# Layer one's projection cut in halves on TensorE, with ScalarE's and VectorE's orders changed to match

### What is the reference?

```python
def L0(x, W, a, beta, mask):             # x: 64 x 128 x 256
    h = einsum('bnc,cf->bnf', x, W)      # projection
    s1, s2 = h @ a1, h @ a2              # two numbers for each node
    e = leaky_relu(s1[:, :, None] + s2[:, None, :], 0.2) * mask
    att = softmax(e, axis=2)
    return elu(att @ h + beta * h)
h = maximum(layernorm(x), 0.0)
x = x + L0(h, L0_gnn_W, L0_gnn_a, L0_gnn_beta, adj)
h = maximum(layernorm(x), 0.0)           # layers 1, 2 and 3 follow, unchanged
```

### What does the change do?

TensorE does the first half of the projection of g+1 (graphs 0 and 1) before the scores and the second half after them; the token transposes of g+2 go between. ScalarE takes `take_probT(g)` and `elu_exp(g-1)` ahead of `take_scores(g+1)`, evacuates the projection in two halves around the exponentials, and normalizes last. VectorE takes the maxima of g+1 ahead of elu of g-1. The diff has the three programs in this order.

```diff
-            def project(g, p):
+            def project(g, p, half):
...
-                for b in range(GB):
+                for b in (2 * half, 2 * half + 1):
...
             def body(g, p):
                 if exists(g + 1):
                     token_rows(g + 1, 1 - p)
-                if exists(g + 2):
-                    turn_tokens(g + 2, p)
...
                 turn_probs(pe, g)
                 if exists(g + 1):
+                    project(g + 1, 1 - p, 0)
                     scores(g + 1)
-                    project(g + 1, 1 - p)
+                if exists(g + 2):
+                    turn_tokens(g + 2, p)
+                if exists(g + 1):
+                    project(g + 1, 1 - p, 1)
                 attend(pe, g, p)
...
             def body(g, p):
                 if exists(g + 1):
                     take_rows(g + 1)
+                take_probT(act, g)
+                if not isinstance(g, int) or g > 0:
+                    elu_exp(act, g - 1)
+                if exists(g + 1):
+                    take_scores(g + 1)
                 if exists(g + 2):
                     take_hT(g + 2, p)
                 if exists(g + 1):
-                    take_scores(g + 1)
-                if not isinstance(g, int) or g > 0:
-                    elu_exp(act, g - 1)
-                take_probT(act, g)
+                    take_hw(g + 1, 1 - p, (0,))
+                    probs(g + 1)
+                    take_hw(g + 1, 1 - p, (1,))
                 if exists(g + 3):
                     norm(g + 3, 1 - p)
                 elif g + 3 - G < 2:
                     next_norm(g + 3 - G)
-                if exists(g + 1):
-                    take_hw(g + 1, 1 - p)
-                    probs(g + 1)
...
                 if exists(g + 1):
                     mask_scores(g + 1)
+                    maxima(g + 1)
                 if not isinstance(g, int) or g > 0:
                     elu(dve, g - 1)
-                if exists(g + 1):
-                    maxima(g + 1)
-                if not isinstance(g, int) or g > 0:
                     residual(dve, g - 1)
                 combine(dve, g, p)
```

More of the change, by code:

```diff
@@ L413, in tensor_program @@
             scores(0)
-            project(0, 0)
+            project(0, 0, 0)
+            project(0, 0, 1)
             turn_tokens(1, 1)
@@ L444, in take_scores, with take_hw @@
                 act.mul(leak[:].rearrange("p a b -> p (a b)"), pS[:], 0.2).then_inc(leak_ready, 1)
-            def take_hw(g, p):
+            def take_hw(g, p, halves):
                 need(act, o_ready, (g - 1) * 2)
                 need(act, bhw_ready, g - 1)
-                for k in range(2):
+                for k in halves:
                     act.wait_ge(w_ready, g * 2 + k + 1)
@@ L512, in scalar_program @@
             take_hT(1, 1)
-            take_hw(0, 0)
+            take_hw(0, 0, (0, 1))
             take_weights()
```

### What did one profiled run look like?

One profiled execution on the slowest core, in us unless ns is written; L12 is line 12 of the kernel. 1 busy time (PEld: TensorE's weight loads), 2 busy tenths in 40 slices (PEclk: granted clock), 3 DMA queues, 4 the chain that ended last, 5 costly groups with the idle time before them and its releaser, 6 DMA issues.

```text
span 1440.7 us, 27904 instructions
## 1 busy us (share of the span) xinstructions
PE 1400.9 (97%) x9653; PEld 1191.8 (83%) x9653; DVE 1072.9 (74%) x2017; ACT 977.4 (68%) x1826; POOL 472.7 (33%) x495
## 2 busy tenths in 40 slices
PE   7999999999999999999999999999998999999998
PEld 5666689888888888888888888888887888888887
DVE  4899878865666766757766667657568898898896
ACT  5888876555655665656566565666557888888886
POOL 2699888700000100100000001001014665656554
PEclk9999999999999999999999999999999999999999
DMA  9100000000000000000000000000000000000001
GB/s 315 38 0 0 0 1 0 1 1 0 1 0 1 0 0 0 0 0 0 0 0 0 0 0 0 0 0 1 1 1 9 23 22 29 22 22 29 22 22 38
DMA packets 23088, 21.66 MB, mean 15 GB/s; under 512 B 3328, under 2 KB 22144, under 8 KB 23040
## 3 DMA queue, kind: packets, MB, share of 16 engines
q1 hardware_dynamic: 23040, 21.05, 4.5%
HBM read 12.66 MB, written 8.39 MB: 15 GB/s over the span
## 4 chain that ended last, share of the span: by engine, by line
PE 60%; issue 15%; POOL 14%; DVE 7%; ACT 2%; DMA 1%; POOLq 1%; DVEq 0%; SPq 0%; ACTq 0%
PE l_pH L978 18%; PE l_pR L978 18%; PE l_pZ L978 9%; POOL l_logit L1588 7%; PE l_pT L1020 6%; PE l_pT L988 3%; POOL x_stream L1607 2%; PE l_pW L363 2%; POOL rstd L148 1%; DVE l_stats L127 1%; POOL l_low L530 1%; DVE x_stream L837 1%; PE l_pT L1003 1%; DVE l_yT_lo L808 1%; PE l_pS L346 1%
## 5 line engine op out<-in xcount | busy, mean ns | idle before, releaser
L145 POOL TENSOR_TENSOR l_ve<-l_mv,eps 128x4 f32<-128x4 f32 x32 | 15.9, 497 | 749.1 <-DVE l_mv L137 749.0
L1192 DVE TENSOR_TENSOR l_aT_lo<-l_pT,l_aT_hi 128x512 fp32r<-128x512 f32 x94 | 63.6, 690 | 120.8 <-ACT l_aT_hi L1108 120.8
L1588 POOL TENSOR_TENSOR l_logit<-l_logit,l_top 128x512 f32<-128x512 f32 x124 | 127.7, 1040 | 58.1 <-DVE l_top L1641 51.7
L1636 DVE TENSOR_TENSOR l_logit<-l_pS,mask 128x512 f32<-128x512 f32 x128 | 84.7, 683 | 41.4 <-PE l_pS L1375 41.3
L1200 DVE TENSOR_TENSOR l_d<-l_hv,l_hT 128x1024 f32<-128x1024 f32 x48 | 59.2, 1234 | 74.4 <-ACT l_hv L1118 73.9
L1118 ACT ACTIVATE l_hv<-l_pH,bh 128x512 f32<-128x512 f32 x96 | 66.2, 689 | 68.2 <-PE l_pH L978 68.2
L1124 ACT ACTIVATE l_hT_hi<-l_hT 128x512 fp32r<-128x512 f32 x64 | 39.5, 633 | 103.3 <-DVE l_hT L1208 103.3
L1522 ACT ACTIVATE l_prob<-l_logit 128x512 f32<-128x512 f32 x128 | 80.5, 630 | 30.6 <-POOL l_logit L1588 27.2
L1020 PEld LDWEIGHTS l_pT<-adjT,l_nat 128*128 128x128 f32 x752 | 90.0, 191 | 7.0 <-issue 4.5
L1108 ACT ACTIVATE l_aT_hi<-l_pT 128x512 fp32r<-128x512 f32 x94 | 54.2, 592 | 59.6 <-PE l_pT L1020 59.6
L1020 PE MATMUL l_pT<-adjT,l_nat 128*128 128x128 f32 x752 | 92.1, 275 | 1.4 <-DVE l_hT_lo L1185 1.4
(11 more groups left out here) (259 smaller groups left out, 4560.6 us busy)
## 6 DMA issues: line engine op xcount, KB each, us to landing
x_stream<-in_x SPq DMA_DIRECT2D x16, 512.0 KB, 8.8
out<-x_stream SPq DMA_DIRECT2D x32, 256.0 KB, 2.2
l_raw_w<-in_L_gnn_w_w SPq DMA_DIRECT2D x3, 512.0 KB, 6.0
l_raw_u<-in_L_gnn_u_w SPq DMA_DIRECT2D x2, 256.0 KB, 7.0
l_u<-in_L_gnn_a SPq DMA_DIRECT2D x1, 256.0 KB, 4.7
W<-in_L_gnn_W SPq DMA_DIRECT2D x1, 256.0 KB, 5.8
l_L_gnn_weight<-in_L_gnn_weight SPq DMA_DIRECT2D x1, 256.0 KB, 8.9
l_L_gnn_Wq<-in_L_gnn_Wq SPq DMA_DIRECT2D x1, 256.0 KB, 5.9
```

The lines of the kernel that those rows point to most:

```text
L1192: dve.tensor_tensor(aT[1][:, k, :], pT[k][:], aT[0][:, k, :].bitcast(F32), ALU.subtract).then_inc(a_lo_ready, 1)
L1588: pool.tensor_tensor(logit[:, r], logit[:, r], bcast(top[:, r], N), ALU.subtract).then_inc(shifted, 1)
L1636: dve.tensor_tensor(logit[:, r], pS[r][:].rearrange("p (m n) -> p m n", n=N), bcast_mid(c.mask[:], M), ALU.add).then_inc(masked, 1)
```

### What were the times without the change?

| what | value |
|---|---|
| median of 3 runs | 1438.95 us (1438.0 to 1439.0) |
| the profiled execution: its time, its span | 1442.46 us, 1440.7 us |
| busy, whole span: PE, DVE, ACT, POOL | 97%, 74%, 68%, 33% |
| busy in the 30 us from 130 to 160 us: PE, DVE, ACT, POOL | 27.98, 29.66, 25.87, 28.12 us |
| first instruction of combine (L284) starts at | 113.91, 124.40, 134.65, 145.12, 155.28 us |
| mean of one, 70 to 160 us: leak (L444), leaky (L564), mask (L568), maxima (L572) | 597, 682, 692, 678 ns |
| ScalarE's wait for GpSimd's factors (L425), 70 to 160 us | 6.6 us in 8 times |
| TensorE's wait for rows_b (L354), 70 to 160 us | 3.0 us in 5 times |

### What was expected?

It took layer 0's closed loop through exp as the bound: 10.8 us, some 10.5 with overlaps, about 11.8 with the bhw collision, 1.4 more in some 12 passes, +17 us. It predicted 1456 us, between 1440 and 1466.

### Did it help?

Change in run time: +1.3%.

The changed kernel took 1457.45 us (median of 4, 1456.03 to 1457.6) against 1438.47 us before (median of 4): ratio 1.0129, 95% interval 1.0113 to 1.0145, or 19 us slower. The profiled executions are less far apart, 1457.4 and 1442.46 us (spans 1455.6 and 1440.7 us), because the traced execution of before was itself 4 us above its median. In it the first combine starts at 39.69 us; in the trace of after it starts at 38.01 us, and in those of the four experiments between 36.3 and 36.9 us. So up to 3 us of a difference between two of these executions can lie ahead of the first combine; why the starts differ was not found. What an order is worth in the passes themselves is therefore read from the first combine to the thirteenth, 12 passes: 126.43 us before (39.69 to 166.12) and 143.30 us after (38.01 to 181.31).

What follows compares the result with a forecast made beforehand.

Steps and rivals of the forecast that it cites:

- this loop: Layer 0's steady passes: combine, low, exp, leak, leaky, reciprocal, mask, maxima, elu, residual in one loop, summed to 10.8 us.
- this collision: Layer 0's passes: the mask meets bhw (1.89 us) and waits up to 1.4 us, or elu waits nearly as long.
- overlaps of neighbours: Around layer 0's loop: overlaps bring the summed 10.8 us to some 10.5 us, no less than the pass before.
- Residual did run free: VectorE in layer 0: residual, which had waited about 1.4 us, runs free, but within the loop already summed.
- The number of passes and the pass: Layer 0: about 11.8 us a pass, 1.4 more in each of some 12 steady passes, +17 us; layers 1 to 3 as before.
- The way to the other side: Layer 0: exp ready in time, TensorE at its own 9.8 us a pass, 0.5 us less in 12 passes, 1433 us; faster 0.12.

### Why was the prediction right, and where it missed?

**The main cause.** ScalarE now computes the exponential of elu of group g-1 ahead of taking the scores of g+1. That exponential waits for GpSimd's `low = min(u, 0)` of g-1, and low waits for VectorE's combine of g-1. So all that is made from the scores of g+1 (ScalarE's leak, which is 0.2 times the scores, and VectorE's leaky scores, mask and maxima) stands behind combine(g-1) and, in VectorE's order, ahead of combine(g), for which the next low waits: a closed loop, and a pass can't be shorter than it. Inside it the mask is held up by GpSimd's `bhw`, beta times the projection of g+1: it took 1.81 us on average for 0.69 us. With that order alone put into the kernel before, it went from 1439.41 to 1453.28 us; with it alone put back in the changed kernel, the time fell from 1457.45 to 1441.99 us. The prediction named this loop and this collision.

**The size of the loop.** The prediction's durations around the loop come to 10.8 us, and it took off 0.3 us for overlaps of neighbours. With `bhw` moved ahead of GpSimd's normalization factors, so that it no longer met the mask, a pass took 10.70 us wherever it ran as straight-line code (the looped ones stand below), as did the changed kernel's own last passes. So the sum without the allowance was right within 0.1 us, and the allowance was too large. The exponential did overlap with leak (leak starts 0.97 us after an exponential of 1.06 us) and the maxima with elu (0.60 us for 0.69 us). But between mask and maxima, elu and residual, where the second reads what the first wrote, the starts lie as far apart as the first one lasts or more: 0.73 us for 0.69 us, and 1.25 us for 1.22 us.

**The collision.** The prediction said that GpSimd's `bhw` would meet the mask, or elu, and cost up to 1.4 us. The mask's mean went from 692 to 1807 ns, 1.1 us. Moving bhw ahead of the factors brought the mask back to 692 ns and the time to 1443.97 us, 13.5 us less. Of these 12.3 us lie in the 12 passes from the first start of combine to the thirteenth (143.30 against 131.00 us). Residual did run free, at 1.23 us instead of 2.3 to 2.5 us, and as forecast that bought nothing beyond the loop already summed. The Trainium skill ("SBUF — State Buffer", section "Who interferes with whom") says that a reduction on this chip never contends for the shared ports. The trace of before agrees: while bhw ran from 131.75 us for 1.89 us, the maxima took the 0.68 us that they take elsewhere:

```profile
131.66 0.68 DVE L572 TENSOR_REDUCE l_top<-l_e 128x4 f32<-128x512 f32 x1
```

**The number of passes and the pass.** The prediction said 1.4 us more in some 12 passes, +17 us, to a pass of 11.8 us. The traces show 1.51 us more on average in 11 passes, 16.6 us, and layers 1 to 3 unchanged within 0.3 us. That the totals agree so well is in part luck: the same four groups, from the eighth combine to the twelfth, took 10.34 us a pass before and 12.02 us after ((169.51 - 121.43) / 4), 1.7 us more and not 1.4, while the other seven lost 1.4 us each.

Passes took 11.8 us in some stretches and 12.1 us in others, and the kernel's text shows which: VectorE and GpSimd run groups 6 to 9 in a hardware loop, with the group's number in a register, and all others as straight-line code. In the trace of after these four passes begin at 109.30, 121.43, 133.57 and 145.70 us and take 12.0 to 12.1 us. With the exponential's order alone they take 11.8 us against 11.55 us for most others, and with bhw moved 10.8 to 11.0 us against 10.7 us for most others. In a pass of straight-line code of the changed kernel, which begins at 85.58 us, bhw starts 6.32 us behind combine's start and residual 1.25 us behind elu's; in the looped pass that begins at 133.57 us these are 6.54 and 1.37 us. The rows of the first:

```profile
91.90 1.90 POOL L527 TENSOR_TENSOR l_bhw<-l_hw,beta 128x1024 f32<-128x1024 f32 x1
...
94.98 1.22 DVE L292 SCALAR_TENSOR_TENSOR l_ex<-l_u,l_ex 128x1024 f32<-128x1024 f32 x1
...
96.23 1.22 DVE L298 SCALAR_TENSOR_TENSOR x_stream<-l_ex,x_stream 128x1024 f32<-128x1024 f32 x1
```

**What it missed.** It gave VectorE's new order no price. With the maxima alone put back behind elu, the 12 passes took 2.8 us less (140.50 against 143.30 us), although nothing left the loop; the median fell by 3.1 us (1457.45 to 1454.38 us), some of it for other reasons, as the start ahead of the first combine was 1.7 us shorter and the last three passes were 1.1 us longer. In the changed order the maxima follow the mask whose result they read, and residual follows elu; before, each had an unrelated instruction in between.

**Why the same collision had cost less before.** The kernel before had a collision too, of residual with bhw, and the changed kernel with the exponential put back has one of elu with bhw (elu took 2.67 us): it still ran at 1441.99 us. With the loop closed and no collision the time was 1443.97 us, with both 1457.45 us. Either alone nearly fits into the old pass; what costs 19 us is both, one after the other. The 2.6 us that stay when the exponential is put back are about the price of the maxima's order, but whether they are was not tried: no kernel had both put back.

**The way to the other side.** A gain was to come if earlier maxima and probabilities let TensorE run at its own pace. TensorE's weight loads waited 9.3 us for probabilities from 70 to 160 us, after 2.4 us before, so that did not come about. Halving the projection, with the moved transposes, showed no effect in the passes: with the maxima back and all the rest in place 12 passes took 140.50 us, with the exponential's order as the only change they took 140.57 us.

### What carries over to other kernels?

In an in-order engine's program a wait delays everything behind it: before an instruction is moved up, ask what it waits for, and whether that hangs on the instruction whose operands it now delays. If it does, add up the whole closed loop: here, with nothing colliding on it, a pass took 0.4 us more than before the change and the kernel 4.6 us more, and a loop of that length has no room for a collision. Where GpSimd's long operation and VectorE's two-input ones may meet, put GpSimd's operation in the gap in which VectorE waits (12.3 us here), and keep an unrelated instruction between two that depend on each other.

### What did the runs show of the hardware that was not expected?

- A VectorE instruction that reads the result of the one directly ahead starts later than one that does not: 1.24 to 1.37 us against 1.14 us after the start of a 128x1024 elu, and 0.72 to 0.73 us against 0.61 us after the start of a 128x512 mask that met nothing. Over a dozen passes the two such pairs came to 2.8 us. That the reading of the result is the reason is argued from these starts and was not tried by itself.
- A very small GpSimd operation can be made long by the same meeting: the addition for 128x4 factors (L145) took 0.20 us alone and 1.18 us while elu or residual ran.
- The same instructions are spaced wider in a hardware loop: in groups 6 to 9 a pass took 0.2 to 0.3 us longer than in straight-line code, in the changed kernel and in those with the exponential's order alone, with the maxima put back and with bhw moved. Which part of the loop costs this was not tried.
- TensorE's granted clock was 0.94 in the stretch from 130 to 160 us, and 1.00 before the change, with waits of up to 1.9 us in its program. Half a projection (8 matmuls) took 3.40 us from 126.53 us, where the granted clock was 0.53 (nearly all at 1.2 GHz), and 1.89 us from 138.66 us, where it was 1.00 (2.4 GHz). Shortly before the slow one TensorE had stood idle for 1.30 us, up to 124.52 us. The pass with the slow one was no longer than the next (12.14 and 12.13 us), as TensorE is not in the loop.
